# A gated cross-attention layer with a top-2 mixture of experts: the early block table from five groups, another order of issues on the DMA queue, and fewer idle products

### Which function is being tuned?

```python
def xattn(q_in, ctx):        # q_in: layernorm(x)
    char2sub = softmax((q_in Wq_c + b)(ctx Wk_s + b)^T * scale) (ctx Wv_s + b)
    sub2char = softmax((ctx Wq_s + b)(q_in Wk_c + b)^T * scale) (q_in Wv_c + b)
    sub2char = interp_linear(sub2char, 128)          # 77 rows -> 128 rows
    gate = sigmoid(concat(char2sub, sub2char) Wg^T + bg)
    return gate * char2sub + (1 - gate) * sub2char

def ffn(xt):                 # xt: layernorm(x), 2048 tokens
    logits = xt @ gate_w.T + gate_b
    top_v, top_i = top_k(logits, 2)
    h0 = xt w0[e]^T + b0[e];  h1 = xt w1[e]^T + b1[e]
    y = (h0 * silu(h1)) w2[e]^T + b2[e]
    return sum over the two choices of softmax(top_v) * y

x = x + tanh(g_xattn) * xattn(layernorm(x), ctx)
x = x + tanh(g_ffn) * ffn(layernorm(x))
```

### Which lines change?

- `EARLY_G` goes from 6 to 5: the early table of 12 blocks is made from the counts of five groups. Its steps on VectorE and TensorE are made in round 9 and not in rounds 10 and 11, in another PSUM bank.
- The counts of a group (`Rcount`) are taken in the round in which its one-hots are made, one round sooner.
- SyncE issues the weights of six blocks, the rows of all twelve early blocks, pads 0 to 3, weights 6 and 7, pads 4 to 7, weights 8 to 11, and then waits for the full table, the pads and the scatters. ScalarE issues no pads any more. Behind that the rows run four blocks ahead of the weights.
- ScalarE loads the table of Silu in round 9 and not after round 12.
- 36 idle products stand in rounds 11 and 12 in place of 60, writing to bank 2.

```diff
@@ -45,11 +45,11 @@
 
 LIST = T + L
 NBLK = 2 * T // L + E - 1
-EARLY_G = 6
+EARLY_G = 5
 K = 12
 NTAB = (NBLK + 3) // 4 * 4
 REST = NBLK - K
-AHEAD = 6
+AHEAD = 4
 NW = 6
 WROW = 2 * H + 4
 IDLE = E - 1
@@ -329,20 +329,20 @@
             for j in range(NW):
                 load_weights(j)
             sp.wait_ge(s_scat, 16 * 2 * G * EARLY_G)
-            for j in range(8):
+            for j in range(K):
                 load_block(j)
             for e in range(4):
                 write_pad(e)
             for j in range(NW, 8):
                 load_weights(j)
+            for e in range(4, E):
+                write_pad(e)
             for j in range(8, K):
-                load_block(j)
-            for j in range(8, 10):
                 load_weights(j)
             sp.wait_ge(s_table, 1)
             sp.wait_ge(s_padw, 16 * (E + 1))
             sp.wait_ge(s_scat2, 16 * 2 * G * (NG - EARLY_G))
-            for j in range(K, 10 + AHEAD):
+            for j in range(K, K + 4):
                 load_block(j)
             landed_least = [[None] * NS, [None] * NS]
 
@@ -351,9 +351,9 @@
                     at = part * NS + b
                     landed_least[part][b:b + 4] = least_16(f"landed_{at}", four(ends_i[0:1, at:at + 4], mybir.EngineType.SP, 16 * NBLK))
 
-            for j in range(10, NBLK):
-                stage(load_block, j + AHEAD)
+            for j in range(K, NBLK):
                 load_weights(j)
+                stage(load_block, j + 4)
                 if j == NBLK - 8:
                     sp.wait_ge(s_ends, 1)
                     read_least(0)
@@ -549,6 +549,7 @@
             for i in range(13):
                 step(B7, i - 3)
                 step(B2, i - 2)
+                once(act.preload_act_table, i == NG + 1, ACT.Silu)
                 step(A4, 2 * i - 2)
                 step(Wth, i - 5)
                 step(C2s, i - 3)
@@ -561,9 +562,6 @@
                 step(Dcp, i - 4)
                 step(Lap, i)
 
-            act.preload_act_table(ACT.Silu)
-            act.wait_ge(s_padm, 1)
-            write_pad = pad_writer(act, mybir.EngineType.Activation)
 
             def F2(j):
                 act.wait_ge(s_f1, j + 1)
@@ -579,7 +577,6 @@
             for k in range(-3, NBLK):
                 stage(F5, k + 1)
                 stage(F2, k + 3)
-                once(write_pad, 0 <= k < 4, k + 4)
 
 
         @block.vector
@@ -794,21 +791,21 @@
 
             def early_counts():
                 dve.wait_ge(s_ecnt, 1)
-                link(dve.tensor_scalar(full_i[:, :], bank[3][0:E, 0:1], 1.0 / L, -0.498, ALU.mult, ALU.add))
+                link(dve.tensor_scalar(full_i[:, :], bank[0][0:E, 0:1], 1.0 / L, -0.498, ALU.mult, ALU.add))
                 dve.tensor_scalar(full[:, :], full_i[:, :], cst[0:E, C_LIST:C_LIST + 1], None, ALU.subtract).then_inc(s_etabv, 1)
 
             def early_experts():
 
                 dve.wait_ge(s_etab, 1)
                 dve.wait_ge(s_etabv, 1)
-                dve.tensor_scalar(taken[:, 0:1], bank[3][0:E, 1:2], float(K), None, ALU.min)
-                link(dve.tensor_tensor(taken[:, 1:2], bank[3][0:E, 1:2], full[:, :], ALU.subtract))
+                dve.tensor_scalar(taken[:, 0:1], bank[0][0:E, 1:2], float(K), None, ALU.min)
+                link(dve.tensor_tensor(taken[:, 1:2], bank[0][0:E, 1:2], full[:, :], ALU.subtract))
                 dve.scalar_tensor_tensor(taken[:, 2:3], taken[:, 1:2], float(K), taken[:, 0:1], ALU.min, ALU.subtract)
                 dve.tensor_scalar(cmp_e[:, :], cst[0:E, C_JS:C_JS + K], taken[:, 0:1], None, ALU.is_ge).then_inc(s_etabv, 1)
 
             def early_rows():
                 dve.wait_ge(s_etab, 2)
-                link(dve.tensor_copy(es_e[:, :, :].rearrange("p a j -> p (a j)"), bank[3][0:1, 16:16 + 2 * K]))
+                link(dve.tensor_copy(es_e[:, :, :].rearrange("p a j -> p (a j)"), bank[0][0:1, 16:16 + 2 * K]))
                 dve.tensor_scalar(e_i[:, 0:K], es_e[:, 0, :], E - 1.0, None, ALU.min)
                 link(dve.tensor_scalar(off_e[:, :], es_e[:, 0, :], float(LIST), None, ALU.mult))
                 link(dve.scalar_tensor_tensor(off_e[:, :], es_e[:, 1, :], float(L), off_e[:, :], ALU.mult, ALU.add))
@@ -816,7 +813,6 @@
                 dve.sem_inc(s_etable, 1)
 
             for i in range(13):
-                once(early_experts, i == EARLY_G + 5)
                 once(LSt, i == 0, 0)
                 if i == 0:
                     centre_weights()
@@ -825,31 +821,32 @@
                 step(B3b, i - 2)
                 once(Lnb, i == 0, 0)
                 step(Rpos, i - 5)
-                once(early_rows, i == EARLY_G + 5)
+                once(early_counts, i == EARLY_G + 4)
                 step(Dap, i - 4)
-                step(Rcount, i - 5)
                 step(C3a, i - 3)
                 once(LSt, i == 2, 2)
                 step(C3b, i - 3)
                 step(C3c, i - 3)
+                once(early_experts, i == EARLY_G + 4)
                 once(LSt, i == 0, 1)
                 step(B1, i - 1)
                 step(Rlog, i - 4)
                 step(Rmax, i - 4)
                 step(Ridx, i - 4)
                 step(C5, i - 3)
+                once(early_rows, i == EARLY_G + 4)
                 step(Wgap, i - 4)
                 step(Roh, i - 4)
                 step(Dst, i - 3)
                 once(Lnb, i == 3, 2)
                 step(Rboth, i - 4)
+                step(Rcount, i - 4)
                 step(Rlate, i - 4)
                 step(Dag, i - 3)
                 step(Rdest, i - 4)
                 step(Dva, i - 3)
                 step(B3a, i - 1)
                 once(Lnb, i == 0, 1)
-                once(early_counts, i == EARLY_G + 4)
                 step(Rplace, i - 4)
                 step(Wrows, i - 4)
 
@@ -1088,17 +1085,17 @@
 
             def early_count_products():
                 pe.wait_ge(s_cntg, EARLY_G)
-                pe.wait_ge(s_ptc, NG)
-                pe.matmul(bank[3][0:E, 0:1], hot[:, EARLY_G, G, :], one16[:, 0:1], start=True, stop=True).then_inc(s_ecnt, 1)
+                pe.wait_ge(s_tT, NG)
+                pe.matmul(bank[0][0:E, 0:1], hot[:, EARLY_G, G, :], one16[:, 0:1], start=True, stop=True).then_inc(s_ecnt, 1)
 
             def early_sums():
                 pe.wait_ge(s_etabv, 1)
-                pe.matmul(bank[3][0:E, 1:2], cst[0:E, C_UT:C_UT + E], full[:, :], start=True, stop=True).then_inc(s_etab, 1)
+                pe.matmul(bank[0][0:E, 1:2], cst[0:E, C_UT:C_UT + E], full[:, :], start=True, stop=True).then_inc(s_etab, 1)
 
             def early_table_products():
                 pe.wait_ge(s_etabv, 2)
-                pe.matmul(bank[3][0:1, 16:16 + K], ones[0:E, 0:1], cmp_e[:, :], start=True, stop=True)
-                pe.matmul(bank[3][0:1, 16 + K:16 + 2 * K], taken[:, 2:3], cmp_e[:, :], start=True, stop=True).then_inc(s_etab, 1)
+                pe.matmul(bank[0][0:1, 16:16 + K], ones[0:E, 0:1], cmp_e[:, :], start=True, stop=True)
+                pe.matmul(bank[0][0:1, 16 + K:16 + 2 * K], taken[:, 2:3], cmp_e[:, :], start=True, stop=True).then_inc(s_etab, 1)
 
             def sums():
                 pe.wait_ge(s_tabv, 1)
@@ -1114,13 +1111,12 @@
 
             for i in range(13):
                 once(fold_gate, i == 2)
-                once(early_count_products, i == EARLY_G + 5)
-                once(idle_products, i >= NG + 3, 24, 0)
+                once(early_count_products, i == EARLY_G + 4)
+                once(idle_products, i >= NG + 3, 12, 2)
                 step(R2, i - 5)
-                once(early_sums, i == EARLY_G + 5)
-                once(early_table_products, i == EARLY_G + 5)
-                once(idle_products, i == NG + 3, 12, 0)
                 step(C1a, i - 3)
+                once(early_sums, i == EARLY_G + 4)
+                once(idle_products, i == NG + 3, 12, 2)
                 step(A3, 2 * i - 1)
                 once(idle_products, i == 2, 16)
                 step(B4, i - 2)
@@ -1130,6 +1126,7 @@
                 step(D6, i - 4)
                 step(B6, i - 2)
                 step(C4, i - 3)
+                once(early_table_products, i == EARLY_G + 4)
                 step(A1, i)
                 step(A3, 2 * i)
                 step(C1b, i - 2)
```

### Where does the old version spend its time?

The page is one execution under the profiler, slowest core; times in us unless marked ns, Lnnn a source line. Parts: engine busy times, 40 slices in busy tenths (PEclk is TensorE's granted clock), DMA queues, the critical chain, the costliest instruction groups (busy, mean ns, idle before and its releaser), DMA issues.

```text
span 164.0 us, 3873 instructions
## 1 busy us (share of the span) xinstructions
PE 131.6 (80%) x1088; PEld 121.2 (74%) x1088; DVE 105.4 (64%) x510; ACT 89.9 (55%) x290; POOL 82.1 (50%) x95
## 2 busy tenths in 40 slices
PE   7977999989889987695749999399999999994000
PEld 7967998968768766484649989289999999993000
DVE  0824756899999998874505586247766677666451
ACT  3356698879687765401314566167667776761000
POOL 6230301027867787786372246426666676667300
PEclk9999999999999999959675999999999999999555
DMA  4999500001110121112985683799989979716486
GB/s 154 321 299 379 140 2 4 0 0 47 35 56 33 38 65 35 33 65 33 364 241 148 170 209 100 209 288 303 306 267 299 276 210 299 221 59 210 157 289 194
DMA packets 23066, 26.87 MB, mean 164 GB/s; under 512 B 3142, under 2 KB 15638, under 8 KB 22790
## 3 DMA queue, kind: packets, MB, share of 16 engines
q1 hardware_dynamic: 19766, 21.39, 44.1%
q0 software_dynamic: 2272, 4.72, 8.3%
q10 hardware_dynamic: 1008, 0.52, 1.1%
HBM read 19.84 MB, written 6.78 MB: 162 GB/s over the span
## 4 chain that ended last, share of the span: by engine, by line
PE 35%; issue 16%; POOL 16%; DMA 12%; DVE 9%; SPq 5%; ACT 4%; DVEq 0%; POOLq 0%; ACTq 0%
POOL y_rows L438 10%; PE bank L1168 7%; PE bank L945 6%; POOL xs_lists L411 5%; DMA y_rows<-yb,xb 3%; DMA yin<-y_rows 2%; DMA xs_lists<-pad 2%; DMA wb<-in_w 2%; DMA xb<-xs_lists 2%; PE bank L1022 2%; SPq L319 2%; PE bank L1179 2%; PE bank L1000 2%; PE bank L997 2%; PE bank L1024 2%
## 5 line engine op out<-in xcount | busy, mean ns | idle before, releaser
L438 POOL DMA_INDIRECT y_rows<-yb,xb x39 | 37.3, 957 | 29.2 <-DVE yb L916 16.3
L1168 PE MATMUL bank<-xT,wb 128*128 128x128 f32 x312 | 44.3, 288 | 3.4 <-DMA wb<-in_w 3.1
L1168 PEld LDWEIGHTS bank<-xT,wb 128*128 128x128 f32 x312 | 40.4, 202 | 4.2 <-DMA wb<-in_w 3.6
L411 POOL DMA_INDIRECT xs_lists<-rows,pos x32 | 32.0, 1001 | 14.8 <-issue 10.5
L575 ACT ACTIVATE sl<-bank,wb 128x128 f32<-128x128 f32 x78 | 28.7, 368 | 17.5 <-PE bank L1168 14.3
L904 DVE SCALAR_TENSOR_TENSOR aT<-bank,wb,sl 128x128 f32<-128x128 f32 x78 | 23.6, 343 | 5.9 <-ACT sl L575 5.8
L912 DVE TENSOR_TENSOR yr<-bank,b_B 128x128 f32<-128x128 f32 x39 | 11.3, 291 | 20.8 <-PE bank L1179 19.9
L1179 PE MATMUL bank<-w_f,aT 128*128 x156 | 23.8, 276 | 0.5 <-DVE aT L904 0.5
L1179 PEld LDWEIGHTS bank<-w_f,aT 128*128 128x128 f32 x156 | 20.6, 193 | 0.7 <-issue 0.7
L570 ACT ACTIVATE xT<-bank 128x128 f32<-128x128 f32 x39 | 10.8, 277 | 10.8 <-PE bank L1157 10.8
L945 PE MATMUL bank<-one 128*128 128x128 bf16 x168 | 15.2, 269 | 1.0 <-POOL one L384 1.0
(11 more groups left out here) (175 smaller groups left out, 252.9 us busy)
## 6 DMA issues: line engine op xcount, KB each, us to landing
wb<-in_w SPq DMA_DIRECT2D x39, 258.0 KB, 3.6
xb<-xs_lists SPq DMA_DIRECT2D x39, 66.0 KB, 3.1
w_f<-in_w SPq DMA_DIRECT2D x1, 1024.0 KB, 9.9
yin<-y_rows SPq DMA_DIRECT2D x1, 1024.0 KB, 5.5
yin<-y_rows SPq DMA_DIRECT2D x4, 256.0 KB, 4.1
out<-x_res SPq DMA_DIRECT2D x4, 256.0 KB, 2.6
y_rows<-yb,xb POOLq DMA_INDIRECT x39, 3.4
x_res<-in_x SPq DMA_DIRECT2D x1, 512.0 KB, 6.5
```

The costliest lines, as they stand in the source:

```text
L411: pool.indirect_dma_start(xs, bass.IndirectOffsetOnAxis(ap=pos[:, g, k, j:j + 1], axis=0), rows[:, G * g + j, k, :], None).then_inc(s_scat ...
L438: pool.indirect_dma_start(ys, bass.IndirectOffsetOnAxis(ap=xb[:, j, D:D + 1].bitcast(I32), axis=0), yb[:, j, :], None).then_inc(s_land[j % ...
L1168: ins = pe.matmul(h_bank(j, h)[:, n * 128:n * 128 + 128], w, xT[:, j % 2, :], start=True, stop=True)
```

### How fast was the old version?

| what | value |
|---|---|
| median of three runs | 165.78 us (165.46 to 165.92) |
| the profiled execution | 165.77 us, its span 164.0 us |
| TensorE busy | 131.6 us, 80% of the span |
| GpSimd busy | 82.1 us, 50% |
| granted TensorE clock, mean | 0.923 of full speed |
| share of the chain that ended last | PE 35%, issue 16%, POOL 16%, DMA 12% |
| weights of a block, from issue to landing (median) | 3.6 us |
| rows of a block, from issue to landing (median) | 3.1 us |
| start of the first and of the last scatter of the attention part | 36.6 and 86.1 us |
| start of the first scatter of results | 93.0 us |
| pace of the blocks from block 12 on, TensorE and GpSimd alike | 1.45 us |

### What happened to the run time?

Faster: a run takes 3.0% less time than it did.

The changed kernel takes 161.07 us (median of 4, 160.21 to 162.79); the kernel before, run beside it, 165.74 us. The ratio is 0.9702, with a 95% interval of 0.9659 to 0.9746: 4.7 us less. The forecast was 157.2 us, with 160.2 us as its upper end: the direction came true, and the gain is a little over half of the forecast one. Some executions of a program fall into a slower state with a lower clock; the ratios and their intervals leave these out, and so differ a little from the quotients of the medians. The profiled execution is the slowest of the four (162.79 us, span 160.8 us, 3.2 us shorter than the span before). Its mean granted clock is 0.890, that of the other three 0.897 to 0.917.

What follows compares the result with a forecast made beforehand. The prediction took the end to be set by when block 11's products start, held by late first rows and late pads and weights. Block 11 at 99.2 us took 8.4 us off 165.8 us: 157.4 us; it predicted 157.2 us, range 154.6 to 160.2 us.

Steps and rivals of the forecast that it cites:

- The early table's steps leave round 11 and load round 9, and count as even: Attention rounds: the table's steps, about 2 us, move to round 9, where VectorE is nearly full; net effect taken as even.
- a reload around the last tanh: Silu table on ScalarE: reloaded around the last tanh, part of the slower case ending at 166.5 us.
- Block 0 starts at 80.6 us, 4.2 us sooner: Start of the expert blocks: rows land during attention, counts end about 79.7 us, first layer starts near 80.6 us.
- the 79 us of the forecast: Row loads during attention: with the table made in round 9, rows of twelve blocks can land by about 79 us.
- the 1.6 us put down for them: Last counts: half of 24 idle products that took 2.72 us, and counts one round sooner, bring them to about 79.7 us.
- Blocks 0 to 3 take 7.0 us at the low clock, and from there to block 11 each takes 1.45 us, with no wait: Early expert blocks: 7.0 us kept, then eight blocks at 1.45 us; block 11 at 99.2 us in place of 107.6 us.
- The last pads land near 91 us and weights 12 near 97.5 us, in time: Transfers for the expert blocks: last pads land near 91 us, weights 12 near 97.5 us, both in time.
- A low clock for all twelve early blocks, which would make it slower: Early blocks: clock stays 0.50, 2.3 us each, 8 us come back; with Silu reload 166.5 us; slower overall had chance 0.04.

### Why the prediction had the direction and missed the size

**The main cause.** The kernel gained because SyncE now issues pads and weights 8 to 11 ahead of the long wait: blocks 10 and 11 no longer wait 2.82 and 0.33 us for weights, and that order alone took 2.8% off. It gained less than forecast, 161.07 us in place of 157.2 us, and the largest single part of these 3.9 us is that the load of the Silu table was put into round 9 of the attention part, where a tanh stands behind it that VectorE waits for: with the load alone put back behind the attention part the changed kernel took 158.75 us against 161.04 us on the same chip, 2.3 us less, and its ratio to the kernel before was 0.9559, which on 165.8 us is 158.5 us. In the profile of the changed kernel the load takes 1.28 us, VectorE stands still for 1.18 us and TensorE for 1.89 us, and in all three profiled executions with such a wait ahead of the early table's sums (1.88 or 1.89 us; two of the changed kernel, one with 60 idle products) TensorE's clock fell from 2.4 to 1.2 GHz between 63.8 and 66 us and stayed there until 73 to 74 us. The last counts of the experts, from which the block work starts, were done at 84.1 us in place of 81.3 us before, and at 80.6 us with the load put back.

How much of the 2.3 us is the wait and how much the clock isn't settled. In profiles, block 0 started at 82.04 us without the load in round 9, at 82.92 us with the load but with the wait of TensorE filled by idle products and the clock held, and at 85.39 us in the changed kernel, so there the wait is 0.9 us and the clock 2.5 us. But both profiled executions of the changed kernel were the slowest of their sets, at a mean clock of 0.890 against 0.897 to 0.919 in the others, and in those the clock may have held in round 9.

**The early table's steps leave round 11 and load round 9, and count as even: this is the step that failed.** It weighed the table's steps alone, about 2 us each way, and put at nothing what else came into round 9: the Silu load, ahead of work that VectorE and then TensorE wait for in program order. The table's steps themselves were not the trouble: with them moved on to round 10 and the load left in round 9, TensorE still stood idle for 1.70 of the 1.89 us in the one profile of it, and with the load moved away and the steps left in round 9 for 0.62 us. Round 11 had spare time, in which ScalarE stood idle for 4.9 us before; round 9 had next to none on VectorE (5.7 of 6.0 us busy in the stretch ahead of it). Both rows are of the kernel before (ScalarE's timeline, then busy time by stretch):

```profile
76.69 0.38 ACT L543 ACTIVATE x3T<-bank 128x256 f32<-128x256 f32 x1 [4.89 <-PE bank L1061]
...
54.00:60.00 6.00, 5.18 (x41) 4.45 (x39) 5.71 (x30) 3.89 (x15) 4.48 (x6) 1.00 0.10 35
```

The forecast had the Silu load only as a reload around the last tanh, in its case for a slower kernel; a second load didn't come, the one load in a full round was enough.

**Block 0 starts at 80.6 us, 4.2 us sooner: missed by 4.8 us.** It started at 85.39 us. The rows of block 0 were there in time, and the wait of 2.25 us for them was gone, as forecast (though the twelve row loads left SyncE from 75.7 to 82.2 us, so that the last landed well after the 79 us of the forecast); but the counts came 2.8 us later than before and took that back. With the late load block 0 started at 81.91 us, still 1.3 us behind the forecast: 0.9 us because the counts were done at 80.6 and not at 79.7 us, and 0.4 us because block 0 starts 1.3 us behind the counts and not 0.9 us. So half as many idle products and counts one round sooner brought the counts forward by 0.7 us (81.3 to 80.6 us) and not by the 1.6 us put down for them. Why isn't shown: the clock fell at 71 to 73 us in both profiles of that kernel, and fewer idle products may have given nothing (159.73 us with 60, 161.04 us with 36, ranges overlapping).

**Blocks 0 to 3 take 7.0 us at the low clock, and from there to block 11 each takes 1.45 us, with no wait: right in size.** Forecast 18.6 us, measured 18.9 us (85.39 to 104.30 us). This part is due to the order in which SyncE issues: pads and weights 8 to 11 ahead of the wait for the full table. With that order alone, and nothing else of the change, block 11 started at 104.25 us, and the kernel took 162.67 us against 166.6 us of the kernel before, a ratio of 0.9723 (0.9608 to 0.9838); the whole change has 0.9702. So the order of issues by itself accounts for a gain as large as the measured one, within that interval. That the early table, the sooner counts, the Silu load and the idle products together added next to nothing as they were placed fits these two ratios, but they come from two chips and can't exclude one per cent either way; with the load put back behind the attention part they added about 1.6% (0.9559 against 0.9723), again from two chips.

**"The last pads land near 91 us and weights 12 near 97.5 us, in time": in time, but not at these moments.** Here the last pad was issued at 93.6 us and weights 12 at 101.8 us, and the blocks waited 0.16 us for weights. When they started 3.4 us sooner, in one of the two profiles with the late load, block 13 waited 0.85 us. SyncE passes four row loads between its waits and weights 12, 2.4 us in that profile (96.16 to 98.55 us), which the forecast had left out.

**A low clock for all twelve early blocks, which would make it slower: didn't happen.** The clock was back at 1.00 from block 3 on, as before. The price given for it was also too high: eleven steps of 2.3 us from block 0 to block 11 make 25.3 us, 6.7 us more than the forecast's 18.6 us, and not 8 us.

### What carries over to other kernels?

When work is moved into an earlier stage, list everything that the change puts there on every engine, and follow each item to who waits behind it in program order: a table load of 1.28 us on an engine that is half idle is not free if a small activation behind it feeds the busiest engine. Such a wait can cost twice where it lets TensorE stand idle, once as itself and once as the clock behind it; against a profiled execution in which the clock had fallen, idle products in the wait brought the first block forward by 2.5 us, and the load behind the attention part by 3.4 us. And an order of issues that puts transfers ahead of a long wait can be tried alone: here it took 2.8% off the kernel before, against 3.0% for the whole change.

### What did the runs show of the hardware?

The granted clock fell after TensorE had stood idle for 1.88 or 1.89 us in round 9 in three of three profiled executions, at moments that lay up to 2 us apart (63.8 to 66 us), and it held through that round in one profiled execution with 1.70 us idle in the same place, as in those with 0.3 or 0.6 us. It also fell between 70 and 74 us in every profiled execution in which it had held until then, that of the kernel before among them (0.62 in the stretch of 70 to 72 us), so a long wait isn't the only thing ahead of a fall. The same program spreads by 2 to 4%: the kernel with the table in round 10 took 159.68 and 161.23 us at mean clocks of 0.93 and 0.92, and 165.03 and 165.84 us at 0.89. Not all of the spread goes with the mean clock: the changed kernel took 159.08 and 161.17 us at 0.917 and 0.907, but also 160.92 us at 0.918. One profile of such a kernel isn't its time.
